# Row maxima of attention taken over pairs of key halves, with the ReLU of a key-difference product

### Which function is being tuned?

```python
x = x + conv_attn(group_norm(x))     # layer 0: deformable sampling, 9 points per pixel and head
t = tokens(x)                        # (2, 4096, 256)
t = t + attn(layer_norm(t))          # layer 1, below
t = t + ffn(layer_norm(t))           # layer 2: 8 experts

def attn(x):
    q, k, v = (conv1d(x, W) + b for W, b in ((Wq, bq), (Wk, bk), (Wv, bv)))   # 3 taps
    logits = einsum('bhqd,bhkd->bhqk', q, k) / sqrt(32)
    p = softmax(logits)                                 # the kernel subtracts each row's maximum
    return x + conv1d(einsum('bhqk,bhkd->bhqd', p, v)) 
```

### What does the change do?

In place of two products of 512 keys reduced one by one, a slot makes one product with the difference of the first and second 512 keys of a 1024-key block and one with the second 512. ScalarE takes the ReLU of the first (max(a, b) = b + max(a - b, 0)), and one VectorE instruction adds the second product and takes the maximum over the columns. Each of the two products has one PSUM bank, in all attention stages, and `above`, where the ReLU goes, is a single buffer. The project stage makes the key difference, in two parts like the keys, and stores it; the attention stages load it. The values hold 33 columns for each block in place of 64 (one column of ones), and the products read a window of 64. Sampling adds its residual in place, which saves a pair of buffers, and loads its next input a few pieces later.

```diff
-                sp.dma_start(self.s["x1"][b, t], self.x1[(n - 1) % 2][:, :]).then_inc(self.x1_out[(n - 1) % 2], 16)
-                if n + 1 < B * TILES:
-                    self.load_x(sp, n + 1)
+                sp.dma_start(self.s["x1"][b, t], self.x[(n - 1) % 2][:, :]).then_inc(self.x1_out[(n - 1) % 2], 16)
+            if m == HALF and 1 <= n < B * TILES - 1:
+                sp.wait_ge(self.x1_out[(n - 1) % 2], 16 * ((n + 1) // 2))
+                self.load_x(sp, n + 1)
...
+                if k >= 2:
+                    sp.wait_ge(diff_lo_made, m + 1)
+                    dst = s["kd"][b, 4 * m:4 * m + 4, :, c * CHUNK:(c + 1) * CHUNK]
+                    for j, part in enumerate((diff_hi, diff_lo, diff_hi)):
+                        sp.dma_start(dst[:, j * HD:(j + 1) * HD, :], part[m][:, :].bitcast(F32)).then_inc(diff_out, 16)
...
+                if kind == 1:
+                    if m:
+                        act.wait_ge(diff_made, m)
+                    act.activation(later[:, :], ps_c[k % 2][:, CHUNK:QB], ACT.Identity, bias=wb[:, kind, m:m + 1]).then_inc(later_made, 1)
                 act.activation(out, ps_c[k % 2][:, :], ACT.Identity, bias=wb[:, kind, m:m + 1]).then_inc(act_got, 1)
+                if kind == 1:
+                    act.wait_ge(diff_made, m + 1)
...
+                    dve.wait_ge(later_made, m + 1)
+                    if m:
+                        dve.wait_ge(diff_lo_made, m)
+                    dve.scalar_tensor_tensor(out=diff[:, :], in0=ps_c[k % 2][:, 0:CHUNK], scalar=wb[:, kind, m:m + 1],
+                                             in1=later[:, :], op0=ALU.add, op1=ALU.subtract).then_inc(diff_made, 1)
...
+                    dve.wait_ge(diff_hi_made, m + 1)
+                    dve.tensor_tensor(diff_lo[m][:, :], diff[:, :], diff_hi[m][:, :].bitcast(F32), ALU.subtract)\
+                        .then_inc(diff_lo_made, 1)
...
-        self.v = [r.sb(f"v{i}", [P, keys // P, 2 * HD]) for i in range(self.VR)]
+        self.v = [r.sb(f"v{i}", [P, keys // P * (HD + 1) + HD - 1]) for i in range(self.VR)]
...
-        self.ps_max = [r.ps(f"max{i}", [P, CHUNK])[:, :] for i in range(max_banks)]
+        self.ps_diff = r.ps("diff", [P, CHUNK])[:, :]
+        self.ps_late = r.ps("late", [P, CHUNK])[:, :]
...
+        for run in self.ending(slot + self.lead):
+            h = run.head
+            if not run.merge and self.c and h + 1 < HEADS:
+                sp.wait_ge(self.diff_mm, self.diff_item(slot - 1) + 1)
+                for g in range(self.c):
+                    self.load_kd(sp, h + 1, g)
+            if run.end == self.per_head * (h + 1) and h + 2 < HEADS:
+                sp.wait_ge(self.diff_mm, self.diff_item(slot - 1) + 1)
+                self.load_kd(sp, h + 2, self.c)
...
-    def bank(self, pe, item):
-
-        n = len(self.ps_max)
-        if item >= n:
-            pe.wait_ge(self.max_got[item % n], item // n)
-        return self.ps_max[item % n]
-
-    def max_chunks(self, pe, slot):
-
-        for run, item, t, j in self.chunks(slot):
-            if t == 0 and j == 0:
-                pe.wait_ge(self.q_in[run.n % self.QR], 16 * (run.n // self.QR) + 16)
-                pe.wait_ge(self.k_in[run.head % self.KR], 16 * (run.head // self.KR) + 16)
-            at = run.kb0 * P + j * CHUNK
-            pe.matmul(self.bank(pe, item), self.q[run.n % self.QR][0:3 * HD, t * P:(t + 1) * P],
-                      self.k[run.head % self.KR][0:3 * HD, at:at + CHUNK], start=True, stop=True).then_inc(self.max_mm, 1)
+    def max_pair(self, pe, slot):
+
+        if not self.pair(slot):
+            return
+        run, t, j = self.pair(slot)
+        g = run.kb0 // OWN_BLOCKS + j
+        if t == 0:
+            kd = self.kd[g]
+            pe.wait_ge(self.q_in[run.n % self.QR], 16 * (run.n // self.QR) + 16)
+            pe.wait_ge(self.k_in[run.head % self.KR], 16 * (run.head // self.KR) + 16)
+            pe.wait_ge(self.kd_in[g][run.head % len(kd)], 16 * (run.head // len(kd)) + 16)
+        q = self.q[run.n % self.QR][0:3 * HD, t * P:(t + 1) * P]
+        pe.wait_ge(self.diff_got, self.diff_item(slot))
+        pe.matmul(self.ps_diff, q, self.kd_tile(run.head, g)[:, :], start=True, stop=True).then_inc(self.diff_mm, 1)
+        pe.wait_ge(self.late_got, self.late_item(slot))
+        at = g * QB + CHUNK
+        pe.matmul(self.ps_late, q, self.k[run.head % self.KR][0:3 * HD, at:at + CHUNK], start=True, stop=True).then_inc(self.late_mm, 1)
...
+    def v_and_ones(self, h, kb):
+        at = kb * (HD + 1)
+        return self.v[h % self.VR][:, at:at + 2 * HD]
...
+    def rise(self, act, slot):
+
+        if self.pair(slot):
+            act.wait_ge(self.diff_mm, self.diff_item(slot) + 1)
+            act.wait_ge(self.late_got, self.late_item(slot))
+            act.activation(self.above[:, :], self.ps_diff, ACT.Relu).then_inc(self.diff_got, 1)
...
             self.exp_block(act, slot)
+        self.rise(act, slot)
         self.fall_off(act, slot)
...
-    def max_got_chunks(self, dve, slot):
-        n = len(self.ps_max)
-        for run, item, t, j in self.chunks(slot):
-            dve.wait_ge(self.max_mm, item + 1)
-            dve.tensor_reduce(self.chunk_max[:, t, j:j + 1], self.ps_max[item % n], AX_X, ALU.max).then_inc(self.max_got[item % n], 1)
+        for v in self.v:
+            dve.memset(v[:, OWN_BLOCKS * (self.c + 1) * (HD + 1):], 1.0).then_inc(self.ones, 1)
+
+    def max_of_pair(self, dve, slot):
+        if self.pair(slot):
+            run, t, j = self.pair(slot)
+            dve.wait_ge(self.diff_got, self.diff_item(slot) + 1)
+            dve.wait_ge(self.late_mm, self.late_item(slot) + 1)
+            dve.tensor_tensor_reduce(self.above[:, :], self.ps_late, self.above[:, :], 1.0, LOWEST, ALU.add, ALU.max,
+                                     self.pair_max[:, t, j:j + 1]).then_inc(self.late_got, 1)
...
-        at = Attention(nc, stack, s, keep, b, c, row_max, 2 if sa else 3)
+        at = Attention(nc, stack, s, keep, b, c, row_max)
...
-        "v": dram("v", [B, HEADS, P, N // P * 2 * HD]),
+        "kd": dram("kd", [B, HEADS, 3 * HD, N // 2]),
+        "v": dram("v", [B, HEADS, P, N // P * (HD + 1)]),
         "part": dram("part", [B, HEADS, QBS, P, CHUNK]),
```

More of the change, by code:

```diff
@@ L42 @@
 REC = 5 * SAMPLES
+LOWEST = -3.0e38
 class Tally:
@@ L774, in add_residual @@
         dve.wait_ge(self.projected, n + 1)
-        if n >= 2:
-            dve.wait_ge(self.x1_out[u], 16 * (n // 2))
-        dve.tensor_tensor(self.x1[u][:, :], self.ps_proj, self.x[u][:, :], ALU.add).then_inc(self.x1_made, 1)
+        dve.tensor_tensor(self.x[u][:, :], self.ps_proj, self.x[u][:, :], ALU.add).then_inc(self.x1_made, 1)
     def scalar(self, act, target):
@@ L908, in stage_project @@
         vT = [r.sb(f"vT{i}", [P, QB]) for i in range(2)]
-        va = [r.sb(f"va{i}", [P, 4, QB // P, 2 * HD]) for i in range(2)]
+        va = [r.sb(f"va{i}", [P, 4, QB // P, HD + 1]) for i in range(2)]
+        later = r.sb("later", [P, CHUNK])
+        diff = r.sb("key_diff", [P, CHUNK])
+        diff_hi = [r.sb(f"diff_hi{i}", [P, CHUNK], F32R) for i in range(2)]
+        diff_lo = [r.sb(f"diff_lo{i}", [P, CHUNK], F32R) for i in range(2)]
         norm = Norm(r, NT)
@@ L917, in stage_project @@
         va_out = r.sem("va_out")
+        later_made, diff_made, diff_hi_made, diff_lo_made, diff_out = (r.sem(n) for n in ("late", "df", "dh", "dl", "do"))
         block = stack.enter_context(nc.Block())
@@ L1152, in __init__ @@
         self.k = [r.sb(f"k{i}", [ROWS, keys], F32R) for i in range(self.KR)]
+        self.kd = [[r.sb(f"kd{g}_{i}", [3 * HD, CHUNK], F32R) for i in range(2 if g == c else 1)] for g in range(c + 1)]
         self.q = [r.sb(f"q{i}", [ROWS, QB], F32R) for i in range(self.QR)]
-        self.v = [r.sb(f"v{i}", [P, keys // P, 2 * HD]) for i in range(self.VR)]
+        self.v = [r.sb(f"v{i}", [P, keys // P * (HD + 1) + HD - 1]) for i in range(self.VR)]
         self.p = [r.sb(f"p{i}", [P, QB]) for i in range(P_SLOTS)]
         self.o = [[r.sb(f"o{i}_{j}", [P, CHUNK]) for j in range(self.OB)] for i in range(c + 1)]
-        self.chunk_max = r.sb("chunk_max", [P, QB // P, 2 * QBS])
+        self.above = r.sb("above", [P, CHUNK])
+        self.pair_max = r.sb("pair_max", [P, QB // P, QBS])
         self.row = r.sb("row", [P, QB // P])
@@ L1163, in __init__ @@
         self.ps_ctx = r.ps("ctx", [P, CHUNK])[:, :]
-        self.ps_max = [r.ps(f"max{i}", [P, CHUNK])[:, :] for i in range(max_banks)]
+        self.ps_diff = r.ps("diff", [P, CHUNK])[:, :]
+        self.ps_late = r.ps("late", [P, CHUNK])[:, :]
         self.k_in = [r.sem(f"k_in{i}") for i in range(self.KR)]
+        self.kd_in = [[r.sem(f"kd_in{g}_{i}") for i in range(2 if g == c else 1)] for g in range(c + 1)]
         self.q_in = [r.sem(f"q_in{i}") for i in range(self.QR)]
@@ L1170, in __init__ @@
         self.ones, self.s_mm, self.exped, self.p_used = r.sem("ones"), r.sem("s_mm"), r.sem("exped"), r.sem("p_used")
```

(115 more changed lines are left out.)

15 lines of the change are left out of this document (8 added, 7 removed).

### What does the profiler show before the change?

How to read it: one execution, slowest core, us unless ns; L and a number is a source line. 1 busy time by engine, 2 the same in 40 slices (tenths; PEclk the granted TensorE clock), 3 DMA queues, 4 the chain that set the end, 5 groups by cost and what they waited for, 6 DMA issues and landing times. The chain is left out here.

```text
span 10421.9 us, 89689 instructions
## 1 busy us (share of the span) xinstructions
PE 7664.2 (74%) x30870; PEld 4061.0 (39%) x30870; DVE 6224.8 (60%) x9530; ACT 2906.0 (28%) x3741; POOL 4898.2 (47%) x4768
## 2 busy tenths in 40 slices
PE   7763334713894799879999778978997999855894
PEld 3363332312442344334444334434443444333563
DVE  7745454634884688768888577858853666421003
ACT  2110000300341144414444232423442455400221
POOL 1017776677676677667776576757500000001003
PEclk9886666856896799979999888988998999966997
DMA  4395554434543444444444455444412111142223
GB/s 143 98 331 192 181 190 161 126 105 137 152 134 114 155 142 132 127 156 130 133 141 127 139 157 164 139 141 142 123 35 80 39 48 48 46 120 93 70 75 107
DMA packets 659418, 1321.10 MB, mean 127 GB/s; under 512 B 170519, under 2 KB 404908, under 8 KB 641808
## 3 DMA queue, kind: packets, MB, share of 16 engines
q0 software_dynamic: 229632, 631.22, 19.7%
q1 hardware_dynamic: 410960, 609.38, 18.9%
q10 hardware_dynamic: 18432, 75.51, 1.8%
HBM read 1012.82 MB, written 303.22 MB: 126 GB/s over the span
## 5 line engine op out<-in xcount | busy, mean ns | idle before, releaser
L666 POOL DMA_INDIRECT sa_slot<-s_table,sa_rec x4608 | 4707.1, 1022 | 2755.8 <-issue 1380.1
L1398 DVE TENSOR_REDUCE a_chunk_max<-a_max 128x1 f32<-128x512 f32 x4096 | 2615.4, 685 | 955.5 <-PE a_max L1282 950.9
L1351 ACT ACTIVATE a_p<-a_s 128x1024 f32<-128x1024 f32 x2048 | 2089.0, 1023 | 2678.7 <-PE a_s L1315 2670.0
L1328 PE MATMUL a_ctx<-a_p,a_v 128*64 128x512 f32 x8192 | 2024.7, 615 | 104.1 <-issue 104.1
L1282 PE MATMUL a_max<-a_k,a_q 96*128 96x512 f32 x4096 | 1760.9, 492 | 428.3 <-DMA a_q<-s_q 201.6
L1282 PEld LDWEIGHTS a_max<-a_k,a_q 96*128 96x128 f32 x4096 | 737.8, 198 | 1837.9 <-issue 814.2
L1315 PE MATMUL a_s<-a_q,a_k 98*128 98x512 f32 x4096 | 1355.8, 415 | 0.0
L823 PE MATMUL sa_sums<-keep_ident,sa_vals 128*128 128x128 f32 x4608 | 691.4, 301 | 850.9 <-DVE sa_vals L764 850.9
L712 DVE TENSOR_TENSOR sa_slot<-sa_slot,sa_q 128x1152 f32<-128x1152 f32 x512 | 692.7, 1353 | 757.4 <-DMA sa_slot<-s_table,sa_rec 757.4
L823 PEld LDWEIGHTS sa_sums<-keep_ident,sa_vals 128*128 128x128 f32 x4608 | 620.3, 157 | 946.7 <-DVE sa_vals L764 867.2
L1328 PEld LDWEIGHTS a_ctx<-a_p,a_v 128*64 128x64 f32 x8192 | 516.1, 138 | 1085.9 <-issue 1063.3
(11 more groups left out here) (205 smaller groups left out, 5489.5 us busy)
## 6 DMA issues: line engine op xcount, KB each, us to landing
sa_slot<-s_table,sa_rec POOLq DMA_INDIRECT x4608, 3.2
s_table<-t_rows ACTq DMA_DIRECT2D x64, 1024.0 KB, 7.4
a_q<-s_q SPq DMA_DIRECT2D x160, 384.0 KB, 4.5
s_part<-a_o SPq DMA_DIRECT2D x160, 256.0 KB, 2.2
t_qwin<-s_dwq SPq DMA_DIRECT2D x64, 512.0 KB, 6.8
t_kvwin<-s_dwkv SPq DMA_DIRECT2D x64, 386.0 KB, 11.5
a_o<-s_part SPq DMA_DIRECT2D x96, 256.0 KB, 3.4
a_k<-s_k SPq DMA_DIRECT2D x16, 1536.0 KB, 9.9
```

The lines of the kernel that those rows point to most:

```text
L666: pool.indirect_dma_start(out=self.slot[g][:, k, :, :, :].rearrange("p c a n -> p (c a n)"), out_offset=None, in_=self.s["table"][n // TIL ...
L1328: mm = pe.matmul(self.ps_ctx[i * 2 * HD:(i + 1) * 2 * HD, :], self.v[run.head % self.VR][:, kb, :], self.p[slot % P_SLOTS][:, i * CHUNK:(i ...
L1351: act.activation(self.p[slot % P_SLOTS][:, :], self.ps_s[slot % 2], ACT.Exp, scale=float(HD) ** -0.5).then_inc(self.exped, 1)
L1398: dve.tensor_reduce(self.chunk_max[:, t, j:j + 1], self.ps_max[item % n], AX_X, ALU.max).then_inc(self.max_got[item % n], 1)
```

### What were the times without the change?

| what | value |
|---|---|
| median of three runs | 10416.93 us (10408.89 to 10431.92) |
| the profiled execution's own time | 10423.66 us |
| its span | 10421.9 us |
| granted TensorE clock, mean | 0.857 |
| PE busy | 7664.2 us (74%) |
| DVE busy | 6224.8 us (60%) |
| POOL busy | 4898.2 us (47%) |
| ACT busy | 2906.0 us (28%) |

### What did the forecast say?

TensorE's program order was taken to set the pace, with VectorE close behind only where sampling runs. The terms 10417 + 145 + 50 - 50 + 20 gave near 10580 us; it predicted 10570 us, between 10360 and 10730.

### Faster or slower?

The edit cost 3.1% of the run time.

The changed kernel takes 10741.44 us (median of eight runs, 10727.93 to 10754.05) where the kernel before takes 10422.21 us in the same series: a ratio of 1.0307, with a 95% interval of 1.0296 to 1.0318, or 319 us more. The profiled execution has a span of 10737.0 us, against 10421.9.

The account below looks back on a forecast made before the run.

Parts of the forecast that it names:

- a chain of three engines over a single PSUM bank: Last attention stage: product, ReLU and add-and-max make TensorE wait 0.65 us for two slots; 448 slots lose 145 us.
- three extra steps and the loads: Project stages' three extra steps, and the loads: together a cost of about 20 us.
- a reduction less buys nothing: Last attention stage: VectorE already waits 219.8 us of 600 for products, so removing 0.68 us a slot gains nothing.
- 50 us of loss in the slots: Stages with sampling: VectorE waits for the ReLU and sampling pieces delay it; about 0.03 us a slot over 1600 slots.
- 50 us of gain in the slots that run ahead: Slots that only run ahead, where VectorE was the limit, gain some 50 us.
- a faster kernel at the gathers' pace: Sampled slots lose bank waits, fall to 2.48 us, ending near 10200 us; faster by over 0.2% had chance 0.25.

### Why the forecast had the direction and half of the size

The forecast was 10570 us, slower, with a range up to 10730 (its terms add up to 10582); the measured time is 10741.44 us. It expected 153 us of loss and 319 came. One of the two main causes was seen ahead: a chain of three engines over a single PSUM bank (the buffer that holds a product until it is read), worth 84 us when the bank was doubled. The other was missed: stores that kept a quarter of the DMA engines busy (25.5%), worth 82 us when they were cut. The rest, about 158 us, is read from the traces and not shown by an experiment.

**The project stages: the step that failed.** These stages make queries, keys and values and store them. The forecast priced the change there, "three extra steps and the loads", at 20 us. They lost 100.6 us. The term left out the stores of the key difference. Where only stores of keys and key differences ran, the trace showed 2 tenths of 16 DMA engines busy and a constant 100 to 109 GB/s, and the values' store, whose landing ends the stage, was issued 22 us after the values were ready, where it had been 2.4. Moving the new stores to ScalarE's queue gave nothing (10738.84 us). Cutting each by head, with the same bytes on the same queue, gave 82 us (10659.84 us) and left 19 us of loss in these stages, close to the 20 that the forecast had for the rest.

Why the uncut stores kept no more than a quarter of the engines busy is not shown. The runs show what went with the quarter: the store's DRAM side begins with 4 heads, and the share was 25.5% at 105 GB/s from one queue (7124 to 7134 us, the keys' stores) and 26% at 105 GB/s from two. With each new store cut into four, 32 rows outermost, it was 70% at 211 GB/s (7058 to 7062 us, the keys' stores still uncut).

The stores of queries and keys have the same 4 heads outermost, before the change and after it. In the kernel before, ScalarE already waits 21.3 us in the traced project stage until a query store has landed, and SyncE stands 9.2 us in the issue of one of the keys' stores. Cutting those as well was not tried.

**The last attention stage: the mechanism right, its size in part by luck.** The forecast said that TensorE, not VectorE, sets the pace there, that a reduction less buys nothing, and that the new chain of product, ReLU and add-and-max over single PSUM banks makes TensorE wait 0.65 us in two slots, 145 us over 448 slots. The trace shows the chain: a bank came free 1.92 us after the product (forecast 2.0), two slots took 4.69 us where they had taken about 4.03, and VectorE, relieved, idled 387 us of 600. With a second bank for the second product, in this stage alone, two slots took 4.18 us and the kernel 10657.14 us, 84 us less; a second ReLU buffer beside it added nothing (10660.07 us).

The 448 slots lost 154 us, close to the 145, but not where the sum had put them. The chain's 0.64 us came in 146 pairs of slots and not in 224, which is 93 us. Another 60 us came in 62 pairs at the turns and ends of runs, which the sum did not have. (A run is the slots of one head and one chunk of queries; at its turn the new row maxima go through the same banks, as a shift for the logits and as the fall, the factor for the older partial sums.) The stage lost 173 us in all, since the slots that run ahead, which make only maxima, cost 19.5 us more (56.5 us from the first fill to the first exponential before, 76.0 after). In those a slot had taken 1.20 us, two products each followed by a reduction at a pace of 0.60 us, and the chain takes 1.69. The changed kernel has two banks for all these products where this stage had three.

**The stages with sampling: small, and its gain did not come.** The forecast gave 50 us of loss in the slots and 50 us of gain in the slots that run ahead, nothing together. The measure is +35 us in one trace each: some 21 between the first and the last exponential of the stages (0.013 us a slot over 1600, where 0.03 was forecast), 17 more from the fill to the first exponential, where the gain had been expected, and 3 less behind the last. In the longest of these stages a slot stays near 2.7 us. In a stretch of 600 us of one of them TensorE's weight loads had waited 87 us for the reductions; they now wait 51 us for the add-and-max and 25 for the ReLU. What VectorE no longer does, 1170 us of busy time in the whole kernel (6224.8 before, 5054.5 after), bought no time.

**The rival, a faster kernel at the gathers' pace, did not come.** A slot would have had to fall to 2.48 us, and it did not move. Its condition, that the bank waits go and no new ones come, did not hold: the trace shows 76 us of them where there had been 87. That these waits alone hold the slot was not tried.

**What is left.** With both repairs the kernel took 10580.15 us, 1.0147 times before. With the second bank 92 us stay in the last attention stage: 22 in the plain pairs, where the first product of the second slot waits for the ReLU (4.20 us against 4.05), 57 at the turns and ends of runs, where shifts and falls share the banks with the products, and 13 in the slots that run ahead. At a turn two exponentials begin 4.21 us apart, with the second bank and without it, where before it was 3.06 us. What would remove these was not tried. The values' part of the change had no share: alone it took 10422.65 us against 10423.71 before. The part that changes the sampling's buffers and loads was not tried alone.

### What carries over to other kernels?

Before work is taken from an engine, read which engine the others wait for in that stage: here nearly a fifth of VectorE's work went and nothing was gained, while the way it went made a chain of three engines over one bank on the one that set the pace. When a chain grows by an engine, give its buffers one more turn, and look for the one that is waited for: a second PSUM bank was worth 84 us, a second SBUF buffer beside it nothing. Count in how many slots a loss per slot can occur before multiplying: here 146 pairs of 224. Price every new store as its own term, by the busy share of the DMA engines while such stores run alone in the trace (25.5% at 105 GB/s here), and try it cut along its outer dimension: the new stores cut into their 4 heads gave 82 us here.

### What did the runs show of the hardware that was not expected?

- Stores whose DRAM side begins with 4 heads kept 25.5% of the 16 DMA engines busy at 105 GB/s from one queue, and 26% at 105 GB/s from two. New stores of 128 rows of 2 KB behind them took 4.7 to 4.8 us each at the issue; cut into four by head, the second and the third of them took 1.8 us each for all four parts, and 70% of the engines were busy at 211 GB/s. On another engine's queue the uncut ones issued in 0.5 to 1.4 us each and only made the keys' stores wait in their place (15.7 us in one issue, 18.5 in two).
- An instruction that adds two operands of 512 columns, one from PSUM and one from SBUF, and takes the maximum cost 692 ns, and 83 ns more for the read of the accumulator, where one reduction of 512 columns had taken 684 ns.
- Weight loads of 64 columns from windows that start at multiples of 33 columns took 137 to 138 ns, as those at multiples of 64 (136 to 139).
